# A graph network kernel: eight destination slots to a source block, three products per tile of messages, one load of ids for two uses

**Trace summary.** One profiled execution on the slowest core, in us unless ns is written; L12 is line 12 of the kernel. 1 busy time (PEld: TensorE's weight loads), 2 busy tenths in 40 slices (PEclk: granted clock), 3 DMA queues, 4 the chain that ended last, 5 costly groups with the idle time before them and its releaser, 6 DMA issues. The chain is left out here.

```text
span 11793.6 us, 174145 instructions
## 1 busy us (share of the span) xinstructions
PE 6097.0 (52%) x42047; PEld 4878.5 (41%) x42048; DVE 5490.5 (47%) x10617; ACT 2204.9 (19%) x6466; POOL 6775.0 (57%) x6936
## 2 busy tenths in 40 slices
PE   5200166665777756665534435555554555643535
PEld 1100045554777644445323324244444444432424
DVE  9200175555555578876734335721113333543425
ACT  0000034442333311110031220011111111122030
POOL 0777547774777767773462350067777777445070
PEclk9555587776555578875555555755555555555555
DMA  9940012222333311116744345580000111134454
GB/s 369 169 46 5 23 52 83 83 83 72 104 104 104 87 46 54 54 47 93 109 167 111 122 135 117 102 69 14 14 13 20 28 28 27 36 106 137 97 177 95
DMA packets 1401293, 1002.71 MB, mean 85 GB/s; under 512 B 950077, under 2 KB 1243772, under 8 KB 1383486
## 3 DMA queue, kind: packets, MB, share of 16 engines
q1 hardware_dynamic: 1006396, 578.07, 22.8%
q0 software_dynamic: 246144, 278.83, 7.7%
q10 hardware_dynamic: 148608, 144.19, 4.2%
HBM read 494.76 MB, written 546.25 MB: 88 GB/s over the span
## 5 line engine op out<-in xcount | busy, mean ns | idle before, releaser
L2500 POOL DMA_INDIRECT msg<-msg,idx x1792 | 1743.1, 973 | 592.9 <-issue 531.7
L976 POOL DMA_INDIRECT run_rows<-rec,idx x1088 | 1065.2, 979 | 1232.6 <-ACT rec L960 992.3
L2330 POOL DMA_INDIRECT cell<-rec,idx x944 | 931.3, 987 | 1007.6 <-ACT rec L2318 725.1
L665 DVE TENSOR_TENSOR oh<-iota_f,rd 128x512 bf16<-128x512 f32 (+1 forms) x1181 | 775.6, 690 | 1280.4 <-PE ps L2252 1015.3
L2052 POOL DMA_INDIRECT cell<-rec,idx x936 | 973.3, 1040 | 401.3 <-issue 284.6
L1729 POOL DMA_INDIRECT rec_d<-rec,idx x880 | 904.0, 1027 | 453.5 <-issue 267.0
L396 POOL DMA_INDIRECT rec_r<-sc_rec,sc_idx x832 | 816.4, 981 | 587.9 <-ACT sc_rec L387 307.0
L946 PE MATMUL ps<-planes,hot 128*128 x4352 | 474.9, 294 | 979.2 <-ACT rec L960 852.2
L931 DVE TENSOR_SCALAR hot<-loc,lane_c 128x512 bf16<-128x512 bf16 x1088 | 406.3, 387 | 958.4 <-PE ps L946 892.2
L946 PEld LDWEIGHTS ps<-planes,hot 128*128 128x128 bf16 x4352 | 363.8, 135 | 1090.7 <-issue 1042.6
L2480 PE MATMUL ps<-w_stn,hft 128*128 x1792 | 597.1, 491 | 405.3 <-ACT hft L2434 396.8
(11 more groups left out here) (419 smaller groups left out, 13675.7 us busy)
## 6 DMA issues: line engine op xcount, KB each, us to landing
loc<-loc_s SPq DMA_DIRECT2D x136, 1024.0 KB
got<-run_rows SPq DMA_DIRECT2D x944, 112.0 KB
got<-rec_d SPq DMA_DIRECT2D x234, 416.0 KB
rec_d<-padd ACTq DMA_DIRECT2D x4, 12480.0 KB
rec_d<-padd ACTq DMA_DIRECT2D x4, 12064.0 KB
cin<-cell SPq DMA_DIRECT2D x224, 136.0 KB, 2.1
loc<-loc_d SPq DMA_DIRECT2D x236, 128.0 KB
cell<-rec,idx POOLq DMA_INDIRECT x1880
```

What stands on the lines that cost most here:

```text
L665: return nc.vector.tensor_tensor(oh, bcast(iota_f[:, :].unsqueeze(1), [P, G, P]), bcast(local.unsqueeze(2), [P, G, P]), ALU.is_equal)
L976: nc.gpsimd.indirect_dma_start(out=out, out_offset=bass.IndirectOffsetOnAxis(ap=idx[:, u, m % HU:m % HU + 1], axis=0), in_=rec[:, m, :], i ...
L2330: nc.gpsimd.indirect_dma_start(out=cells, out_offset=bass.IndirectOffsetOnAxis(ap=idx[:, n, g:g + 1], axis=0), in_=rec[:, n, g, :], in_off ...
L2500: nc.gpsimd.indirect_dma_start(out=msgs, out_offset=bass.IndirectOffsetOnAxis(ap=idx[:, n, g:g + 1], axis=0), in_=msg[:, n, g, :], in_offs ...
```

**Old kernel.**

| what | value |
|---|---|
| the profiled execution | 11795.48 us |
| its span | 11793.6 us |
| busy: PE, PEld, DVE, ACT, POOL | 6097.0, 4878.5, 5490.5, 2204.9, 6775.0 us |
| granted TensorE clock, mean | 0.584 |
| DMA, mean | 85 GB/s |
| line 2330, POOL, indirect DMA to cells | x944, 931.3 us busy |
| line 960, ACT, copies of 448 values of picked rows | x1088, 566 ns each |
| line 1042, PE, products of `sum_runs` | x11328 |

**Computes.**

```python
summed = jax.ops.segment_sum(x[src], dst, num_segments=num_nodes)      # layers 1 and 3, two sums each
...
t = h @ stn4_w + stn4_b                                                # layer 2
new_pseudo = jnp.clip(pseudo + t[col] - t[row], 0.0, 1.0)
basis2, idx2 = spline_basis(new_pseudo)
return spline_conv(x, row, col, basis2, idx2, conv_w, conv_b)
```

**Modification.** RUN goes from 4 to 8. TILES_D becomes 1008, NTD 42, NID 63, DSETS 126, SSETS 176. A set now has 8 slots a partition: its rows take two PSUM banks, one copy of 896 values and one indirect DMA of 1792 B a partition; the slots' ids come in loads of 2048 KB in place of 1024 KB. `sum_runs` with coordinates picks from a table that ScalarE lays out in the pitch of the sums, so that the ids of the sums serve both. `sum_out_rows` adds the three parts in three products of 33 columns to the same column, in place of one of 66 and one of 33, and needs no addition at the end. The records of ids grow from 3 to 5 words.

```diff
-RUN = 4
+RUN = 8
+PAYW = RUN // 2 + 1
...
+            HR = RUN // 2
...
                                 for g in range(RUN):
-                                    mm = nc.tensor.matmul(ps[:, m % RING, g * W:(g + 1) * W], hot[:, m % RING, g * P:(g + 1) * P],
+                                    mm = nc.tensor.matmul(ps[:, 2 * (m % RING) + g // HR, g % HR * W:(g % HR + 1) * W], hot[:, m % RING, g * P:(g + 1) * P],
                                                           flat[:, ds(ids[m % HU] * W, W)], start=True, stop=True)
...
-                                nc.scalar.copy(rec[:, m, :].bitcast(BF16), ps[:, m % RING, 0:RUN * W]).then_inc(s_fill, 1)
+                                nc.scalar.copy(rec[:, m, :].bitcast(BF16).rearrange("p (h w) -> p h w", h=2),
+                                               ps[:, 2 * (m % RING):2 * (m % RING) + 2, 0:HR * W]).then_inc(s_fill, 1)
...
-                    flat = planes[:, :, :].rearrange("p b w -> p (b w)")
+                    table = sb_in(c, "table", [P, ABANKS * 512], BF16)
+                    s_table = sem_in(c, "table")
...
+                    @block.scalar
+                    def _(act):
+                        if planes is None:
+                            return
+                        for q in range(ABANKS):
+                            b0, nb = q * PER_BANK, min(PER_BANK, NB - q * PER_BANK)
+                            nc.scalar.copy(table[:, q * 512:q * 512 + nb * AW].rearrange("p (b w) -> p b w", w=AW)[:, :, 0:12],
+                                           planes[:, b0:b0 + nb, 3 * AW:3 * AW + 12]).then_inc(s_table, 1)
+
                     @block.tensor
                     def _(pe):
-                        def pick(i, n, ids):
+                        def pick(i, n, at):
                             k = i * R + n
                             pe.wait_ge(s_node, k + 1 + R)
                             pe.wait_ge(s_here, k + 1)
                             for g in range(G):
                                 mm = nc.tensor.matmul(ps[:, 6 + n % 2, g * 12:(g + 1) * 12], node_hot[:, n, g * P:(g + 1) * P],
-                                                      flat[:, ds(ids[g] * W + 3 * AW, 12)], start=True, stop=True)
+                                                      table[:, ds(at[g], 12)], start=True, stop=True)
                             mm.then_inc(s_pick, 1)
 
...
                         def turn(i, last):
-                            at = block_ids(ENG.PE, "da", i * STEP, ABANKS * 512 - AW, STEP)
-                            if planes is not None:
-                                ids = block_ids(ENG.PE, "d", i * STEP + G, NB - 1, STEP - G if last else STEP)
+                            at = block_ids(ENG.PE, "da", i * STEP, ABANKS * 512 - AW, STEP if last or planes is None else STEP + G)
                             for n in range(R):
                                 k = i * R + n
                                 if planes is not None and not (last and n == R - 1):
-                                    pick(i + (n + 1) // R, (n + 1) % R, ids[n * G:(n + 1) * G])
+                                    pick(i + (n + 1) // R, (n + 1) % R, at[(n + 1) * G:(n + 2) * G])
...
-                            pick(0, 0, block_ids(ENG.PE, "d", 0, NB - 1))
+                            pe.wait_ge(s_table, ABANKS)
+                            pick(0, 0, block_ids(ENG.PE, "da", 0, ABANKS * 512 - AW))
...
                                 for g in range(G):
                                     col = at[m % R * G + g]
-                                    nc.tensor.matmul(flat[:, ds(col, 2 * W)], oh[:, n, g, :], upper(n, g, 0, 2), start=False, stop=False)
-                                    mm = nc.tensor.matmul(flat[:, ds(col + W, W)], oh[:, n, g, :], upper(n, g, 2, 3), start=False, stop=False)
+                                    for q in range(3):
+                                        mm = nc.tensor.matmul(flat[:, ds(col, W)], oh[:, n, g, :], upper(n, g, q, q + 1), start=False, stop=False)
                                 mm.then_inc(s_sum, 1)
...
-                            sums = ps[:, q, 0:nb * 2 * W].rearrange("p (b s w) -> p b s w", s=2, w=W)
-                            to = acc[:, q * PER_BANK2:q * PER_BANK2 + nb, :]
-                            nc.vector.tensor_copy(to, sums[:, :, 0, :]).then_inc(s_kept, 1)
-                            v.wait_ge(s_kept, 2 * q + 1)
-                            nc.vector.tensor_tensor(to, to, sums[:, :, 1, :], ALU.add).then_inc(s_kept, 1)
+                            nc.vector.tensor_copy(acc[:, q * PER_BANK2:q * PER_BANK2 + nb, :],
+                                                  ps[:, q, 0:nb * 2 * W].rearrange("p (b w) -> p b w", w=2 * W)[:, :, 0:W]).then_inc(s_kept, 1)
+                        v.wait_ge(s_kept, ABANKS2)
 
```

More of the change, by code:

```diff
@@ L118, in build @@
         src_d = dram("src_d", (P * TILES_D,))
-        run_ids = dram("run_ids", (P * SSETS, 3))
+        run_ids = dram("run_ids", (P * SSETS, PAYW))
         loc_s = dram("loc_s", (SSETS * RUN * P,), BF16)
@@ L755, in _ @@
                         then(nc.vector.tensor_scalar(hist_i[:, :], hist[:, :], float(RUN - 1), None, ALU.add))
-                        then(nc.vector.tensor_scalar(hist_i[:, :], hist_i[:, :], 2, None, ALU.arith_shift_right))
+                        then(nc.vector.tensor_scalar(hist_i[:, :], hist_i[:, :], RUN.bit_length() - 1, None, ALU.arith_shift_right))
                         then(nc.vector.tensor_copy(runs[:, :], hist_i[:, :]))
@@ L1146, in source_runs @@
                 locs, loc_tile = sb_in(c, "locs", [P, TILES_D]), sb_in(c, "loc_tile", [P, 8, P], BF16)
-                empty = sb_in(c, "empty", [P, SSETS, 3])
+                empty = sb_in(c, "empty", [P, SSETS, PAYW])
                 k, s_srcs, s_turned, s_kept, s_io, s_ld, s_num, s_tile, s_shift, s_took, s_empty, s_far, s_quads = (sem_in(c, n) for n in (
@@ L1208, in _ @@
                         then(nc.vector.memset(empty[:, :, :].rearrange("p b w -> p (b w)").bitcast(BF16), 255.0))
-                        nc.vector.memset(empty[:, :, 2].bitcast(I32), 1 << 20).then_inc(s_empty, 2)
+                        nc.vector.memset(empty[:, :, PAYW - 1].bitcast(I32), 1 << 20).then_inc(s_empty, 2)
                         v.wait_ge(s_ld, 16)
@@ L1225, in _ @@
                         then(nc.vector.tensor_tensor(pay[:, :, :].rearrange("p b w -> p (b w)").bitcast(BF16).rearrange(
-                            "p (b h) -> p b h", h=6)[:, :, 0:RUN], loc[:, :, :], none[:, :, :], ALU.add))
+                            "p (b h) -> p b h", h=2 * PAYW)[:, :, 0:RUN], loc[:, :, :], none[:, :, :], ALU.add))
                         v.wait_ge(s_num, 1)
-                        then(nc.vector.tensor_copy(pay[:, :, 2].bitcast(I32), number[:, :]))
+                        then(nc.vector.tensor_copy(pay[:, :, PAYW - 1].bitcast(I32), number[:, :]))
                         then(nc.vector.tensor_copy(number_f[:, :], number[:, :]))
@@ L1245, in turn_ids @@
         def turn_ids():
-            FULL_Q, LAST_Q = SSETS * RUN // P, SSETS * RUN % P
+            FULL_Q = SSETS * RUN // P
+            assert FULL_Q * P == SSETS * RUN and FULL_Q <= 16
             with ExitStack() as c:
-                back, loc = sb_in(c, "back", [P, SSETS, 3]), sb_in(c, "loc", [P, SSETS * RUN], BF16)
-                by_set = sb_in(c, "by_set", [P, FULL_Q + 1, P], BF16)
+                back, loc = sb_in(c, "back", [P, SSETS, PAYW]), sb_in(c, "loc", [P, SSETS * RUN], BF16)
+                by_set = sb_in(c, "by_set", [P, FULL_Q, P], BF16)
                 turned = ps[:, 0:2, :].rearrange("p b n -> p (b n)").bitcast(BF16)
@@ L1256, in _ @@
                         sp.dma_start(back[:, :, :], run_ids.rearrange("(b p) w -> p b w", p=P)).then_inc(s_io, 16)
[L1257 to L1261, removed]
+                        sp.wait_ge(s_kept, 1)
+                        sp.dma_start(loc_s.rearrange("(q r p) -> r q p", r=P, p=P), by_set[:, :, :]).then_inc(s_io, 16)
+                        sp.wait_ge(s_io, 32)
                     @block.vector
@@ L1267, in _ @@
                                               back[:, :, :].rearrange("p b w -> p (b w)").bitcast(BF16).rearrange(
-                                                  "p (b h) -> p b h", h=6)[:, :, 0:RUN]).then_inc(s_loc, 1)
-                        nc.vector.tensor_copy(to_run[:, :], back[:, :, 2].bitcast(I32)).then_inc(s_idx, 1)
+                                                  "p (b h) -> p b h", h=2 * PAYW)[:, :, 0:RUN]).then_inc(s_loc, 1)
+                        nc.vector.tensor_copy(to_run[:, :], back[:, :, PAYW - 1].bitcast(I32)).then_inc(s_idx, 1)
                         v.wait_ge(s_turned, 1)
-                        nc.vector.tensor_copy(by_set[:, 0:FULL_Q, :].rearrange("p q x -> p (q x)"), turned[:, 0:FULL_Q * P]).then_inc(s_kept, 1)
-                        nc.vector.tensor_copy(by_set[0:LAST_Q, FULL_Q, :], turned[0:LAST_Q, FULL_Q * P:(FULL_Q + 1) * P]).then_inc(s_kept, 1)
```

(8 more changed lines are left out.)

**Effect.** Faster: a run takes 3.5% less time than it did.

The kernel after takes 11377.11 us (median of 4 runs, 11362.55 to 11416.63), the kernel before 11797.32 us (4 runs): the ratio is 0.9647, 95% interval 0.9624 to 0.9669, 420 us less.

The account below looks back on a forecast made before the run. Phases end one by one, each costed alone, with sends held by DMA transfers. 360 + 65 + 65 + 45 - 100 - 85 - 50 - 20 = 280 us less, 11505 us; predicted 11500, 8 in 10 between 11370 and 11640.

Parts of the forecast that it names:

- Sends: Four sends: each from about 355 to 265 us, set by DMA time of 245 us, not issue alone (225); 360 us less.
- Third convolution's sum: Summing products in the third convolution: sharing a column register cuts a group from 1.54 to 1.25 us, 220 groups, 65 less.
- Sum with coordinates: Coordinate summing loop: one load of ids and quicker picks, 59 turns of 8.34 us become 63 of 6.8, 65 less.
- The longer order: Added cost of more issues and turns: destination pass 100 us more, cells 85 more, three plain sums 50 more.
- The finding of runs: TensorE's products in the stage that finds runs: 101 us fall to 54, 45 us less.
- sorting and clearing: Sorting the cells and clearing, under the padded order: 20 us more.
- The strongest way to end slower: Four sends bound by transfers queued behind 2048 KB id loads, staying about 350 us; only 20 us gained there, kernel 11845 us.

**Why the prediction was right in the whole and off in its terms.**

**The main cause.** Each of the four sends (one-hot picks, then one indirect DMA for each set of 128 runs) is bound by GpSimd's issue of the DMAs: 0.97 us busy and 0.30 us to the next, for pieces of 896 B, of 1792 B and for issues that write nothing. With 8 slots a run the issues fall from 272 to 176 a send, and a send from 355 to 240 us, 459 us less in four. 176 times 1.28 us is 225 of the 240 us. When every issue was followed by one that writes nothing, a send took 459 us, 1.30 us an issue with no byte more written. With the longer runs alone, the kernel took 11554 us against 11827, 273 less, as the longer destination order took back a part.

The traces have the same median of 0.97 us for pieces of 896 B (line 976 before), for pieces of 1792 B (line 979 after) and for none (line 986 of the empty issues). What GpSimd does in that time was not shown.

**Sends: this step failed; the bound that was set aside was the real one, and the term was too small.** The prediction put issue alone at 225 us, but let a send be held at 265 us by transfers, since the bytes would grow 1.3 times and DMA time to 245 us. It took a DMA share of 0.53 from one stretch of 100 us, where the whole send had 0.49. The bytes grew 1.19 times (60.2 to 71.9 MB), since the written rows hardly grew (24.6 to 25.7 MB beside 35.7 and 46.1 MB of loads of ids), and DMA time only 1.09 times (179 to 195 us). GpSimd was not stopped for long: 176 issues in 240 us are 1.36 us each, where 0.06 us of the 0.08 above 1.28 are in the issues themselves, 1.035 us in the mean against 0.979 before, for a reason that no run shows. The term was 360 us and measured 459.

The DMA time of the loads grew 1.14 times for 1.29 times the bytes (112 to 128 us), that of the written rows fell (69 to 66 us) for 1.04 times the bytes, and the packets of both became fewer and larger (4896 to 3168, and 13008 to 11200). Whether the time goes by their number or their size was not shown.

**Third convolution's sum: the mechanism was right, the size too small.** The prediction expected products that share a column register to be faster, 1.25 us a group, 65 us less. It measured 1.03 us a group (225.7 us over 220), 114 us less. In this stage TensorE pays 0.118 us for each column expression that its sequencer forms, 8 in a group before and 4 after: at 12 products a group it was busy for 241.0 us with 8 expressions (the third part beside the other two) and for 137.4 us with 4 (after), 880 expressions apart. With the same 12 products and 8 expressions the stage took 340 us, with 12 products in an order that alternates among 4 formed ones 230 us. With the three products as the only change and 4 slots a run, it took 225 us, so the gain owes nothing to the sends. What then holds the stage is VectorE, busy for 224 of 226 us.

**Sum with coordinates: this step failed.** The prediction took a turn of 16 tiles from 8.34 to 6.8 us, 65 us less over 63 turns. It took 7.69 us, and the four more turns ate it: 6 us less. Two things were wrong. The picks were to be quicker without computed columns; but each pick has a column expression of its own either way, and four still take 0.54 us against 0.59 to 0.64, the register work going from 55 to 37 ns a pick. And dropping one load of ids does shorten the gap from 2.99 to 1.95 us, but not all of it reaches the turn. Alone, this part made the stage 43 us shorter (492 to 449 us over 59 turns, 0.73 us a turn). What the stage waits for after, over 300 us of it, longest first:
```profile
PEld ps L1039 <- issue: 119.3, 97, 2.5
...
DVE node_hot L1076 <- DMA loc<-loc_d: 81.1, 78, 2.5
...
PE ps L1039 <- DVE both L1090: 70.9, 65, 2.4
```
VectorE's wait for the slots' ids by DMA and TensorE's for VectorE's sums are there beside the gap. Of three turns in a row, from gap to gap, the timeline shows where they fall:
```profile
7008.34 0.35 DVE L1076 TENSOR_SCALAR node_hot<-loc,lane_c 128x512 bf16<-128x512 bf16 x1 [1.25 <-DMA loc<-loc_d]
...
7009.62 0.54 PE L1039 MATMUL ps<-table,node_hot 128*128 x4 [1.04 <-DVE both L1090]
...
7012.78 0.54 PE L1039 MATMUL ps<-table,node_hot 128*128 x4 [1.95 <-DVE node_hot L1076]
...
7019.77 0.54 PE L1039 MATMUL ps<-table,node_hot 128*128 x4 [1.94 <-DVE both L1090]
```
The turn from 7012.78 takes 6.99 us, close to the forecast, and TensorE has no other wait of size in it. The turns beside it take 8.44 and 8.58 us: in the first TensorE waits a further 0.52 and 1.04 us for VectorE, which ahead of the second wait had itself waited 1.25 us for the slots' ids. This goes on through the stage, mostly 7.0 to 7.4 us and 7.9 to 8.8 us in turn, where before nearly every turn took 8.34 or 8.35 us. So the step that failed is the path: once the gap is shorter, VectorE and its loads come last in every second turn, and the prediction gave them no time. Why it is every second turn, and what earlier loads would bring, was not tried.

**The longer order: right in kind, somewhat light.** Forecast 100, 85 and 50 us more for the destination pass, the cells and the plain sums; measured 122, 88 and 48. In the destination pass 72 issues at the 1.34 us of before (1258 us over 936) are 97 us; the other 25 us are a rise to 1.37 us for all 1008, which no run explains. The finding of runs was forecast 45 us less, by TensorE's busy time alone, and its stretch gave 64; the waits between its pieces shrank with them (idle time ahead of the products fell from 22.6 to 5.2 us).

**The whole.** Three gains were taken too small (sends by 99, third convolution by 49, finding of runs by 19); against them one gain was taken too large (coordinates by 59) and the cost of the longer order too small by 23; of 20 us for sorting and clearing the traces leave 6. That turns the forecast 280 us less into the 379 between the traces; between the medians it is 420, as the profiled execution of after was its longest. The median of 11377 us lies 7 us inside the low end of the range, 11370 us, and 123 us below the forecast: the direction, and which terms would be large, were forecast rightly, but that the time fell inside the range was near to luck, and needed the coordinates' miss to offset a part of the others. The strongest way to end slower, sends held at 350 us by their transfers, did not come: the DMA engines were at 0.77 over a send, and the issues alone need 225 of its 240 us.

**What to carry to other kernels.**

Count the indirect DMAs that GpSimd issues in a stage and multiply by what one takes in the trace (here 1.28 us from start to start): if that is the stage's time, try fewer and longer pieces; here they took a send from 355 to 240 us at 1.19 times the bytes. How far that goes was not tried; in the stretch of after with a DMA share of 0.91 over 100 us, issues started 1.36 us apart in the mean. Then price every other stage that walks the padded order, which here took back 258 of the 524 us that the sends and the finding of runs gained. Count too the distinct register expressions in TensorE's addresses, not the products: three products at one address took 0.115 us a tile, two at two 0.244 us. And when a wait is shortened in a loop with several waits of like length, look at single turns and not only at their mean, and expect only a part of it back (here 0.65 us a turn for a gap shorter by 1.04 us).

**What the runs showed of the hardware that was not expected.**

Operations of twice the size in the sends took less than twice the time. After:
```profile
L962 ACT CAST rec<-ps 128x896 bf16<-128x896 f32 x704 | 577.6, 952 | 35.3 <-PE ps L948 35.3
...
L933 DVE TENSOR_SCALAR hot<-loc,lane_c 128x1024 bf16<-128x1024 bf16 x704 | 341.7, 498 | 583.7 <-PE ps L948 525.4 <-DMA loc<-loc_s 52.5 <-issue 2.5
```
VectorE's one-hot of 1024 values takes 498 ns, against 387 ns for 512 before; ScalarE's copy of 896 values takes 952 ns, against 566 ns for 448.

The granted TensorE clock, 0.50 to 0.51 in a send before, is 0.71 in the one shown after; every clock record of the two traces is 0.50 or 1.00, and windows read from 0.50 (1000:1020 us of before) to 1.00 (80:100 us), so that 0.71 is a mean of the two. TensorE was busy for 0.48 of that stretch after and 0.33 before. It is not on the path there.

The subtractions of VectorE and of GpSimd both took longer where VectorE had hardly any idle time left. In the third convolution's sum before, their subtractions, with idle time behind the bar:
```profile
L2117 POOL TENSOR_TENSOR part<-part 128x132 f32<-128x132 f32 x219 | 106.0, 485 | 222.4 <-ACT part L2108 222.0
...
L2148 DVE TENSOR_TENSOR part<-part 128x132 f32<-128x132 f32 x220 | 67.1, 305 | 128.1 <-POOL part L2117 128.1
```
The same two after, at equal sizes:
```profile
L2126 POOL TENSOR_TENSOR part<-part 128x132 f32<-128x132 f32 x220 | 130.3, 603 | 100.6 <-ACT part L2117 97.0
...
L2157 DVE TENSOR_TENSOR part<-part 128x132 f32<-128x132 f32 x220 | 89.5, 407 | 2.4 <-POOL part L2126 2.4
```
GpSimd's went from 485 to 603 ns and VectorE's from 305 to 407 ns; VectorE's share of the stage from 0.59 to 0.99. With the third part put beside the other two, which brought VectorE's idle time back, they were 480 and 308 ns again, at the products' count and width of after. With the three products as the only change, VectorE at 0.99 of the stage, they were 572 and 402 ns. That one engine slows the other was not shown.
